# Local attention reordered to change TensorE's division three times a tile, and the causal input stage's statistics and power moved one slot ahead

**Profiler page.** The page is one execution under the profiler, slowest core; times in us unless marked ns, Lnnn a source line. Parts: engine busy times, 40 slices in busy tenths (PEclk is TensorE's granted clock), DMA queues, the critical chain, the costliest instruction groups (busy, mean ns, idle before and its releaser), DMA issues. The chain is left out here.

```text
span 2655.9 us, 61092 instructions
## 1 busy us (share of the span) xinstructions
PE 2410.1 (91%) x21356; PEld 1506.3 (57%) x21440; DVE 2113.5 (80%) x5975; ACT 1779.0 (67%) x4218; POOL 1454.5 (55%) x1491
## 2 busy tenths in 40 slices
PE   5699999999898999999989946799999999699997
PEld 2377777776565777777756623355555554345443
DVE  7788888887777888888867766788888886388887
ACT  7777878877445787787764455266666666466664
POOL 6777777775225777777742264133333333265554
PEclk8899999999999999999999966699999999799998
DMA  4111111111011111111110013322222221000000
GB/s 123 24 32 34 33 32 34 32 33 33 14 33 30 34 34 30 34 33 31 38 23 17 12 54 107 102 62 68 74 72 70 69 68 38 1 13 13 13 13 17
DMA packets 81088, 108.04 MB, mean 41 GB/s; under 512 B 31957, under 2 KB 57361, under 8 KB 76049
## 3 DMA queue, kind: packets, MB, share of 16 engines
q1 hardware_dynamic: 79744, 103.61, 15.3%
q10 hardware_dynamic: 1040, 0.52, 0.1%
HBM read 48.27 MB, written 16.78 MB: 24 GB/s over the span
## 5 line engine op out<-in xcount | busy, mean ns | idle before, releaser
L1455 DVE TENSOR_REDUCE maxima<-scores_a 128x1 f32<-128x512 f32 (+3 forms) x1024 | 429.9, 482 | 71.5 <-PE scores_a L1353 71.2
L538 POOL TENSOR_TENSOR rnorm<-sumsq,mhalf 128x16 f32<-128x16 f32 x128 | 372.9, 2913 | 133.0 <-DVE sumsq L781 132.8
L1335 POOL TENSOR_SCALAR_AFFINE_SELECT probs_t<-probs_t 128x384 f32<-128x384 f32 (+1 forms) x512 | 196.8, 409 | 366.5 <-ACT probs_t L1437 366.5
L1435 ACT ACTIVATE probs_t<-scores_b 128x1024 f32<-128x1024 f32 x256 | 262.3, 1025 | 163.0 <-PE scores_b L1401 163.0
L550 POOL TENSOR_TENSOR rot_a<-rot_a,rot_b 128x512 f32<-128x512 f32 x128 | 211.1, 1649 | 148.3 <-DVE rot_b L755 148.3
L1351 PE MATMUL scores_a<-k_stack,q_stack 96*128 96x512 bf16 (+3 forms) x1024 | 239.7, 310 | 8.1 <-PEq L1053 6.4
L546 POOL TENSOR_TENSOR rot_a<-rot_a,rot_b 128x512 f32<-128x512 f32 x128 | 216.8, 1693 | 0.0
L1353 PE MATMUL scores_a<-mk 128*128 128x128 bf16 x1024 | 194.5, 225 | 0.0
L677 PEld LDWEIGHTS o_ps<-v,probs_t 128*64 128x64 f32 x2048 | 128.9, 137 | 93.3 <-issue 92.8
L1401 PE MATMUL scores_b<-q_stack,k_stack 128*128 128x384 bf16 (+3 forms) x940 | 164.5, 294 | 16.7 <-issue 9.7
L1366 PE MATMUL o_t_quad<-probs_t,values_quad 128*32 128x512 f32 (+3 forms) x2048 | 177.2, 441 | 2.6 <-POOL probs_t L1335 2.6
(11 more groups left out here) (210 smaller groups left out, 6856.8 us busy)
## 6 DMA issues: line engine op xcount, KB each, us to landing
vx<-v SPq DMA_DIRECT2D x256, 130.0 KB, 2.4
q_stack<-qk_split SPq DMA_DIRECT2D x96, 192.0 KB
k_stack<-qk_split SPq DMA_DIRECT2D x96, 192.0 KB
qk_split<-qk_parts SPq DMA_DIRECT2D x16, 768.0 KB, 3.7
out_dram<-out SPq DMA_DIRECT2D x16, 256.0 KB, 2.3
s_shifted<-S SPq DMA_DIRECT2D x32, 127.0 KB
wq<-in_L_ffn_wqkv SPq DMA_DIRECT2D x2, 768.0 KB, 5.5
q_stack<-neg_max_parts SPq DMA_DIRECT2D x96, 8.0 KB, 1.8
```

The source lines that it names most:

```text
L538: pool.tensor_tensor(rn[:, :], ss[:, :], mhalf[:, :], ALU.pow).then_inc(q["rn"].sem, 1)
L1335: pool.affine_select(diag, diag, [[0, n_], [1, P]], ALU.is_ge, 0.0, base=0, channel_multiplier=-1).then_inc(cut.sem, 1)
L1435: act.activation(PT[u][c][:, 0:1024], B[:, 0:1024], ACT.Exp).then_inc(ex.sem, 1)
L1455: last = dve.tensor_reduce(MX[g][:, hh % GH, i:i + 1], A[:, OFF[i]:OFF[i] + (i + 1) * P], AX, ALU.max)
```

**Starting point.**

| | before |
|---|---|
| time, median of 3 runs | 2657.89 us (2655.51 to 2657.89) |
| profiled execution, its own time | 2657.67 us |
| span of the profile | 2655.9 us |
| PE busy over the span | 2410.1 us (91%) |
| DVE / ACT / POOL busy | 2113.5 (80%) / 1779.0 (67%) / 1454.5 us (55%) |
| local attention, powers of the norms (line 538) start | 103.0 to 1360.7 us, both layers with a feed-forward between |
| 500 to 526 us, in local attention | PE 26.00, DVE 22.82, ACT 20.83, POOL 18.99 us busy; granted clock 1.00 |
| 1523 to 1630 us, in the causal input stage | PE 55.60, DVE 66.98, ACT 56.46, POOL 57.47 us busy; granted clock 0.67 |

**Task.**

```python
# local attention, in each of two layers (8 heads of 64, windows of 64)
h = shift_token(x)
q, k, v = split(h @ wqkv)
q, k = l2norm(q) * qs, l2norm(k) * ksc
q, k = rotary_xpos(q, k)
o = local_attention(q, k, v)      # softmax over the own window and the one before, masked
x = x + o @ wo
# causal attention, its input (two residual streams, here X and S)
x = x + layernorm(s)              # the new X
qkv = layernorm(x) @ w_attn + b_attn
```

**Modification.** In local attention the same operations are put in another order on four engines. TensorE now does, in a slot: transposes of the first half of the probabilities of tile n-3 and of the input of n (whole array), probabilities times v of tile n-4 (128 x 64), masks and scores of n-2 (64 x 64), and then all whole-array work: transposes of output and probabilities, K, output and V projections, transposes of k, Q projection, transposes of q of n-1. Probabilities times v of a tile thus come one slot later. On ScalarE the first copy of the transposed probabilities moves next to the second, and the copies of v and k and the squares of q to the slot's end, so that the second half of the exponentials stands before the copy of q. VectorE's and GpSimd's operations are rotated in the same manner. In the causal input stage the statistics and the power of slot s+1 are issued within slot s, and the `settle` semaphore increments there are dropped.

```diff
             @block.gpsimd
             def _(pool):
-                    if has(n, 2):
...
-                        pool.tensor_tensor(rn[:, :], ss[:, :], mhalf[:, :], ALU.pow).then_inc(q["rn"].sem, 1)
...
                         pool.tensor_tensor(A1[:, K_], A1[:, K_], A2[:, K_], ALU.add).then_inc(q["radd"].sem, 1)
+                        after(pool, q["ssm"], i)
...
+                        pool.tensor_tensor(rn[:, :], ss[:, :], mhalf[:, :], ALU.pow).then_inc(q["rn"].sem, 1)
             @block.tensor
             def _(pe):
...
-                    if has(n, 2):
-                        i, b, t = tile(n - 2)
...
-                        last.then_inc(q["tq"].sem, 1)
-                    if has(n, 0):
-                        i, b, t = tile(n)
...
-                        pe.transpose(HP, xst[i % 2][:, :], ident[:, :]).then_inc(q["hps"].sem, 1)
-                    if has(n, 2):
-                        i, b, t = tile(n - 2)
...
-                                pe.matmul(SC[queries, par, :, :], mk[rows, 5, rows], mk[rows, own_mask, :].unsqueeze(1).to_broadcast([WIN, NG, P]),
...
                     if has(n, 3):
...
                             last = pe.transpose(R[1][:, p * P:(p + 1) * P], PP[:, p, :], ident[:, :])
...
+                    if has(n, 0):
+                        i, b, t = tile(n)
...
+                        pe.transpose(HP, xst[i % 2][:, :], ident[:, :]).then_inc(q["hps"].sem, 1)
+                    if has(n, 4):
+                        i, b, t = tile(n - 4)
...
+                            pe.matmul(o[WIN:P, :], PT[:, j, WIN:P], VN[t][:, h, :], start=True, stop=True)
+                            last = pe.matmul(o[0:WIN, :], PT[:, j, 0:WIN], VX[t][:, h, :], start=True, stop=True)
+                        last.then_inc(q["pv"].sem, 1)
                     if has(n, 2):
                         i, b, t = tile(n - 2)
...
+                                pe.matmul(SC[queries, par, :, :], mk[rows, 5, rows], mk[rows, own_mask, :].unsqueeze(1).to_broadcast([WIN, NG, P]),
+                                          start=True, stop=False, skip_group_check=True)
                         after(pe, q["eq"], i)
                         after(pe, q["ek"], i)
...
                         pe.matmul(QK[:, Q_], HT[:, t * P:(t + 1) * P], wq[:, Q_], start=True, stop=True)\
                             .then_inc(q["qkps"].sem, 1)
-                    if has(n, 3):
-                        i, b, t = tile(n - 3)
...
-                        last.then_inc(q["pv"].sem, 1)
+                    if has(n, 1):
+                        i, b, t = tile(n - 1)
...
+                            last = pe.transpose(R[0][:, p * P:(p + 1) * P], QKN[:, p * P:(p + 1) * P], ident[:, :])
+                        last.then_inc(q["tq"].sem, 1)
             @block.scalar
             def _(act):
...
-                    if has(n, 2):
-                        i, b, t = tile(n - 2)
...
-                        act.activation(VN[t][:, :, 0:DH], R[0][:, :].rearrange("p (h d) -> p h d", d=DH), ACT.Copy).then_inc(q["ev"].sem, 1)
                     if has(n, 3):
                         i, b, t = tile(n - 3)
...
                             last = act.activation(PP[:, j, :], SCH[:, j, :], ACT.Exp, bias=mx[:, j:j + 1])
                         last.then_inc(q["ex"].sem, 1)
-                    if has(n, 1):
-                        i, b, t = tile(n - 1)
...
-                        act.activation(SQ[:, Q_], QK[:, Q_], ACT.Square).then_inc(q["sq"].sem, 1)
                     if has(n, 2):
                         i, b, t = tile(n - 2)
...
-                        act.activation(KT[:, t % 2, :, :].rearrange("p a k -> p (a k)"), R[1][:, :], ACT.Copy).then_inc(q["ek"].sem, 1)
...
                         act.activation(QT[:, :, :].rearrange("p a b -> p (a b)"), R[0][:, :], ACT.Copy).then_inc(q["eq"].sem, 1)
-                    if has(n, 3):
-                        i, b, t = tile(n - 3)
...
-                        act.activation(PT[:, 0:4, :].rearrange("p a b -> p (a b)"), R[1][:, :], ACT.Copy).then_inc(q["ept"].sem, 1)
...
                     if has(n, 3):
                         i, b, t = tile(n - 3)
...
+                        act.activation(PT[:, 0:4, :].rearrange("p a b -> p (a b)"), R[1][:, :], ACT.Copy).then_inc(q["ept"].sem, 1)
...
                         act.activation(PT[:, 4:8, :].rearrange("p a b -> p (a b)"), R[0][:, :], ACT.Copy).then_inc(q["ept"].sem, 1)
...
                             last = act.activation(PP[:, j, :], SCH[:, j, :], ACT.Exp, bias=mx[:, j:j + 1])
...
+                    if has(n, 1):
+                        i, b, t = tile(n - 1)
...
+                        act.activation(VN[t][:, :, 0:DH], R[0][:, :].rearrange("p (h d) -> p h d", d=DH), ACT.Copy).then_inc(q["ev"].sem, 1)
...
+                        act.activation(KT[:, t % 2, :, :].rearrange("p a k -> p (a k)"), R[1][:, :], ACT.Copy).then_inc(q["ek"].sem, 1)
+                    if has(n, 0):
+                        i, b, t = tile(n)
...
+                        act.activation(SQ[:, Q_], QK[:, Q_], ACT.Square).then_inc(q["sq"].sem, 1)
             @block.vector
             def _(dve):
...
+                    if has(n, 1):
+                        i, b, t = tile(n - 1)
...
+                        dve.tensor_tensor(halves(A2, 0), halves(QK, 0)[:, :, ::-1, :], table(t, 2).rearrange("p h (two d) -> p h two d", two=2),
+                                          ALU.mult).then_inc(q["rot"].sem, 1)
+                    if has(n, 2):
+                        i, b, t = tile(n - 2)
...
+                        dve.tensor_reduce(mx[:, :], SCH, AX, ALU.max, negate=True).then_inc(q["nmx"].sem, 1)
+                    if has(n, 1):
+                        i, b, t = tile(n - 1)
...
+                        dve.tensor_tensor(heads(QKN, 1), heads(A1, 1), rn[:, HEADS:2 * HEADS].unsqueeze(2).to_broadcast([P, HEADS, DH]),
+                                          ALU.mult).then_inc(q["qkn"].sem, 1)
+                    if has(n, 4):
+                        i, b, t = tile(n - 4)
...
+                        dve.tensor_tensor(xs, xs, WP, ALU.add).then_inc(q["xadd"].sem, 1)
                     if has(n, 0):
                         i, b, t = tile(n)
...
                         dve.tensor_tensor(heads(A1, 1), heads(QK, 1), table(t, 1), ALU.mult)
...
-                        dve.tensor_tensor(halves(A2, 1), halves(QK, 1)[:, :, ::-1, :], table(t, 3).rearrange("p h (two d) -> p h two d", two=2),
-                                          ALU.mult).then_inc(q["rot"].sem, 1)
                     if has(n, 1):
                         i, b, t = tile(n - 1)
...
                                           ALU.mult).then_inc(q["qkn"].sem, 1)
                     if has(n, 0):
                         i, b, t = tile(n)
...
+                        dve.tensor_tensor(halves(A2, 1), halves(QK, 1)[:, :, ::-1, :], table(t, 3).rearrange("p h (two d) -> p h two d", two=2),
...
-                    if has(n, 3):
-                        i, b, t = tile(n - 3)
...
-                        dve.reciprocal(rech, OH[:, :, :, DH]).then_inc(q["d3"].sem, 1)
-                    if has(n, 0):
-                        i, b, t = tile(n)
...
                         dve.tensor_scalar(ss[:, :], ss[:, :], 1e-24, None, ALU.max).then_inc(q["ssm"].sem, 1)
...
+                        dve.tensor_tensor(heads(A1, 0), heads(QK, 0), table(t, 0), ALU.mult)
                     if has(n, 3):
                         i, b, t = tile(n - 3)
...
+                        dve.reciprocal(rech, OH[:, :, :, DH]).then_inc(q["d3"].sem, 1)
...
                         dve.tensor_tensor(ON[:, :, :].rearrange("p (b h) d -> p b h d", b=2), OH[:, :, :, 0:DH],
                                           rech.unsqueeze(3).to_broadcast([P, 2, 4, DH]), ALU.mult).then_inc(q["d3"].sem, 1)
-                    if has(n, 0):
-                        i, b, t = tile(n)
...
-                        dve.tensor_tensor(heads(A1, 0), heads(QK, 0), table(t, 0), ALU.mult)
...
-                        dve.tensor_tensor(halves(A2, 0), halves(QK, 0)[:, :, ::-1, :], table(t, 2).rearrange("p h (two d) -> p h two d", two=2),
-                                          ALU.mult).then_inc(q["rot"].sem, 1)
-                    if has(n, 1):
-                        i, b, t = tile(n - 1)
...
-                        dve.tensor_reduce(mx[:, :], SCH, AX, ALU.max, negate=True).then_inc(q["nmx"].sem, 1)
-                    if has(n, 0):
-                        i, b, t = tile(n)
...
-                        dve.tensor_tensor(heads(QKN, 1), heads(A1, 1), rn[:, HEADS:2 * HEADS].unsqueeze(2).to_broadcast([P, HEADS, DH]),
-                                          ALU.mult).then_inc(q["qkn"].sem, 1)
-                    if has(n, 3):
-                        i, b, t = tile(n - 3)
...
-                        dve.tensor_tensor(xs, xs, WP, ALU.add).then_inc(q["xadd"].sem, 1)
                 def _(pool):
...
+                    def power(s):
```

(188 more changed lines are left out.)

55 lines of the change are left out of this document (15 added, 40 removed).

**Estimate beforehand.** TensorE was taken to bound local attention, and the path round the statistics the causal input stage. Savings of 41 and 25 us, together 66 us, gave 2592 us, with a range of 2550 to 2638 us.

**Effect.** Run time went down by 2.6%.

The changed kernel takes 2587.28 us (median of four runs, 2585.14 to 2591.54) against 2657.89 us of the kernel before measured beside it; the ratio is 0.9737, with a 95% interval of 0.9722 to 0.9752. That is 70.6 us less.

A forecast was written before the change was run, and what follows sets the result against it.

The forecast's parts named there:

- 41 us from local attention: Local attention: the tile falls from 8.67 to 8.35 us, 0.32 us x 128 tiles = 41 us less.
- 25 us from the causal input stage: Causal input stage: statistics and powers one slot ahead leave the path, 1.5 us x 17 slots = 25 us less.
- A change of the division: TensorE in local attention: three of six boundaries disappear, some 0.1 to 0.2 us each, about 0.4 us a tile.
- The 0.17 us for which the weight loader idles: Local attention, masks and scores: at division boundaries the weight load stands 0.17 us behind nothing but issue.
- The output projection's wait for the transposed output: Local attention: this 0.28 us wait should shrink, with whole-array transposes and the K projection now lying between.
- ScalarE's tighter loop: Local attention: loop about 8.1 us; in the slower case 0.57 us exposed a tile, +32 us; slower overall 0.08.
- 7.2 us a slot: Causal input stage: guessed slot bound by TensorE's projections, ScalarE's five passes and VectorE's six microseconds, from 8.7 us.
- a loss of 11 us: Causal input stage, statistics alone ahead: power left in its slot, slot about 7.9 us, 11 of 31 us lost.

**Why the prediction was right.**

**What cost the time.** The prediction added 41 us from local attention and 25 us from the causal input stage; 40.4 and 30.4 us were measured. 40.4 of the 70.6 us come from the new order of local attention: with it alone, and the causal input stage of before, the kernel took 2617.65 us against 2658.03 of the kernel before measured beside it. Its cause is the three changes of TensorE's division a tile that fall away (from products on the whole array to products on 128 x 64 or 64 x 64 parts of it, and back; six a tile before, three after). Two of them removed alone, by moving the masks directly ahead of the scores and leaving every other engine's order, brought 25.7 us and a tile of 8.45 us instead of 8.67; six put into the changed kernel, by three small products on a 64 x 64 part that nothing waits for, cost 83.8 us more than three such products on the whole array, 0.114 us a change by the tile (9.27 against 8.59 us). Three changes at 0.114 us are 0.34 of the 0.36 us that a tile became shorter. The remaining 30.4 us come from the causal input stage, and there from the statistics: taken one slot ahead alone, with the power where it was, they made the kernel 29.6 us faster.

**A change of the division was put at 0.1 to 0.2 us.** It is 0.114 us, at the range's lower end, with the clock at full speed (granted clock 1.00 in this stage, that is 2.4 GHz). The traces show what is different at a boundary: with the small product on a 64 x 64 part its weights are loaded at its own start (504.41 us both), whereas on the whole array they were loaded 0.43 us ahead, while the product before still ran. That this is the whole of the 0.114 us isn't shown. The Trainium skill, "TensorEngine Tiling (Array Packing)", section "Tiling Modes", says that switching the mode drains the engine, as opposed to switching between tiles of a mode; this case's traces agree, and add the 0.114 us. The 0.17 us for which the weight loader idles at such a boundary, from which the prediction read the cost, are no measure of it: with the small products on the whole array the loader also idles between steps of one division (0.24 to 0.33 us) while the products go on. What counts is the distance from one step's start to the next less the length of the step.

**Local attention was put at 41 us: 0.32 us a tile over 128 tiles.** It gave 40.4 us, and that the two are so close is luck: two errors cancel. A tile gained 0.36 us (from 8.67 us), which would be 46 us over 128 tiles, but the ends of a layer take some of it back: in the first layer the feed-forward begins 20.0 us earlier (652.72 against 672.71 us) and not 0.36 x 64 = 23 us. From the last power of the layer to that point it now takes 29.50 us instead of 27.66, and the first four tiles, which follow each other by 7.17 to 7.50 us before, now do so by 7.64. The prediction had no term for the ends. With the masks alone moved, the time from the last power of the first layer to the first of the second stays at 171.0 us (171.1 before), while the whole new order has 173.6; that it is the later product with v, and not the other engines' rotated order, fits the traces, but no run separates the two.

**The output projection's wait for the transposed output should have shrunk.** It didn't, and it was never a cost. The weight loader waits 0.28 us for ScalarE's copy after as before, while TensorE still runs the K projection: that starts at 501.15 us, and the output projection at 502.01, 0.86 us later. The V and Q projections, of the same size, are also followed after 0.86 us.

**ScalarE's tighter loop was the strongest reason for a slower kernel, at 0.57 us exposed a tile.** The second half of the exponentials now stands directly ahead of the copy of q that the scores need, and the loop had been put at 8.1 us. The copy does close in: it starts at 506.81 us and ends at 507.43, and the scores' weights are loaded at 507.49, 0.06 us after it and 0.27 us after the masks'. But that 0.27 us is the same with the masks alone moved and ScalarE's order as before; and before, from the masks to the next step it took 0.34 us with one change of the division, 0.23 without it. So the copy costs an estimated 0.04 us a tile at most, not 0.57. No slack is seen behind it, though: a still shorter order on TensorE would probably meet it.

**The causal input stage was put at 25 us, 7.2 us a slot.** It gave 30.4. The mechanism was right, that the statistics bind a slot and leave the path when they are taken one slot ahead; the slot was mis-sized. The sum took 1.5 us off each of 17 slots of 8.7 us, but that average mixes three early slots of 6.10 to 6.83 us with twelve of 9.40 us. The early ones gained 1.8 us together; the twelve went from 112.8 to 83.5 us, and nine of them now take 6.55 us each, with VectorE busy for 27.4 and ScalarE for 26.3 of 30 us (1555 to 1585 us). TensorE's clock, which the sum had taken as given, may have a part in this: over 107 us from about the stage's start the granted clock is 0.76 on average after the change and was 0.67, a mix of the 1.2 and 2.4 GHz levels, and in the later slots a q/k product of 512 columns is shown with 861 ns on average where it had 1090. How much of the gain is the clock's alone wasn't separated.

**The power didn't have to move with the statistics.** The prediction took the two together, and before it was tried a loss of 11 us was expected with the power left in its slot. With the statistics alone ahead ScalarE still waited 0.58 to 1.77 us a slot, and a slot took 6.92 us instead of 6.55, but the kernel gained 29.6 of the 30.4 us. By the trace of the whole change, the moved power and a fill of 3.51 us stand ahead of a cast once, VectorE waits 5.46 us for it, and that slot takes 11.22 us where the longest there was 7.81 with the power left behind.

**What to carry to other kernels.**

Where TensorE is full from start to start, group its steps by division of the array, and price each boundary at about 0.11 us at full clock (measured here between the whole array and 64 x 64 parts); read it from start-to-start distances, not from the idle time of the weight loader. The ends of a software pipeline can take back part of what a steady tile gains, here 2 to 3 us a layer after a step moved one slot later, so short loops gain less than the steady tile promises. When an engine's queue is rearranged to take one wait off the path, look at what now stands behind the moved operation in the first slots, where one-time work still shares the queue.

**What the runs showed of the hardware that was not expected.**

GpSimd's fill of a stack can hold up VectorE on data that it has nothing to do with. On the timeline of the kernel after, early in the causal input stage:

```profile
1492.47 3.51 POOL L1089 MEMSET q_stack<- 64x4096 f32 x1
...
1492.77 3.23 DVE L1202 TENSOR_SCALAR cin_neg_mean<-cin_mv 128x8 f32<-128x8 f32 x1
...
1498.94 0.17 DVE L1202 TENSOR_SCALAR cin_neg_mean<-cin_mv 128x8 f32<-128x8 f32 x1
```

The same operation on eight elements a partition takes 0.17 us by itself and 3.23 us beside the fill, and it ends within 0.02 us of the fill. The kernel before shows it too: there two of the 18 such operations took 3.49 and 2.98 us, each beside a fill, and the median 0.17. The Trainium skill, "SBUF — State Buffer", section "Who interferes with whom", describes a pair of SBUF ports that GpSimd and, in some of its modes, VectorE hold exclusively for a whole instruction, so that the loser waits and doesn't share; these rows look like it, but no run here tells which port it was.
